# Second halves of two neighbouring experts' outputs in one scatter, in a cross attention and 32-expert feed-forward kernel

**Trace summary.** How to read it: one execution, slowest core, us unless ns; L and a number is a source line. 1 busy time by engine, 2 the same in 40 slices (tenths; PEclk the granted TensorE clock), 3 DMA queues, 4 the chain that set the end, 5 groups by cost and what they waited for, 6 DMA issues and landing times.

```text
span 210.2 us, 2823 instructions
## 1 busy us (share of the span) xinstructions
PE 144.2 (69%) x740; PEld 121.0 (58%) x740; DVE 114.2 (54%) x375; ACT 80.2 (38%) x227; POOL 107.3 (51%) x131
## 2 busy tenths in 40 slices
PE   1245877487963836796699497782897859295682
PEld 0123866376852625685599396661896748274461
DVE  1498999968972403485455452651555464240372
ACT  3324766366553201560454542632435253210002
POOL 5322144777778750046566377274566737477000
PEclk9999999999999996999879969997599999889699
DMA  4999999999999959355687853363435411016996
GB/s 134 341 345 340 338 340 341 365 374 372 370 374 377 379 174 303 103 138 155 163 275 188 247 152 92 102 173 87 128 94 141 125 46 45 18 48 183 344 330 201
DMA packets 42800, 46.49 MB, mean 221 GB/s; under 512 B 4169, under 2 KB 40725, under 8 KB 42780
## 3 DMA queue, kind: packets, MB, share of 16 engines
q1 hardware_dynamic: 37584, 37.17, 57.2%
q0 software_dynamic: 4608, 8.54, 11.7%
q10 hardware_dynamic: 588, 0.53, 0.8%
HBM read 27.95 MB, written 22.45 MB: 240 GB/s over the span
## 4 chain that ended last, share of the span: by engine, by line
PE 31%; issue 16%; another core or an unknown queue 11%; POOL 11%; ACT 11%; DVE 10%; DMA 7%; ACTq 0%; POOLq 0%; DVEq 0%
PE bank L898 14%; PE bank L915 7%; POOL rows_in L345 6%; PE bank L885 4%; ACT xT L479 4%; DMA rows_out<-w_all,pick_idx 3%; DMA w_all<-rows_out 3%; POOL rs L335 2%; DVE S L562 2%; POOL rows_out L361 2%; PE bank L876 2%; PE bank L959 2%; DMA x_all<-in_x_dram 1%; DVE st L522 1%
## 5 line engine op out<-in xcount | busy, mean ns | idle before, releaser
L361 POOL DMA_INDIRECT rows_out<-w_all,pick_idx x64 | 62.7, 980 | 53.7 <-DVE w_all L749 32.7
L898 PE MATMUL bank<-xT,w_all 128*128 128x128 f32 (+2 forms) x256 | 45.3, 324 | 11.5 <-ACT xT L479 10.1
L898 PEld LDWEIGHTS bank<-xT,w_all 128*128 128x128 f32 x256 | 39.5, 207 | 15.2 <-issue 15.0
L345 POOL DMA_INDIRECT rows_in<-n_row,slot_all x32 | 32.2, 1005 | 15.2 <-issue 8.5
L479 ACT ACTIVATE xT<-bank,nws 128x256 f32<-128x256 f32 x64 | 26.7, 472 | 29.6 <-PE bank L885 20.0
L745 DVE TENSOR_TENSOR act_t<-sg,bank 128x256 f32<-128x256 f32 x32 | 13.4, 419 | 44.7 <-ACT sg L484 29.4
L915 PE MATMUL bank<-w_all,act_t 128*128 128x256 f32 x92 | 28.3, 417 | 11.8 <-DVE act_t L745 6.5
L915 PEld LDWEIGHTS bank<-w_all,act_t 128*128 128x128 f32 x92 | 16.6, 202 | 15.4 <-issue 14.4
L484 ACT ACTIVATE sg<-bank 128x256 f32<-128x256 f32 x32 | 12.3, 384 | 33.5 <-PE bank L898 18.9
L749 DVE COPY w_all<-bank 128x512 f32<-128x512 f32 x32 | 22.0, 687 | 4.7 <-issue 1.9
L885 PE MATMUL bank<-ident,xg 128*128 128x128 f32 x92 | 16.4, 290 | 0.0
(11 more groups left out here) (122 smaller groups left out, 214.6 us busy)
## 6 DMA issues: line engine op xcount, KB each, us to landing
w_all<-in_L_ffn_w_dram SPq DMA_DIRECT2D x12, 1024.0 KB, 10.7
rows_in<-xT SPq DMA_DIRECT2D x32, 264.0 KB, 6.8
xg<-rows_in SPq DMA_DIRECT2D x32, 264.0 KB
w_all<-rows_out SPq DMA_DIRECT2D x3, 1024.0 KB, 6.2
rows_out<-w_all,pick_idx POOLq DMA_INDIRECT x64, 6.4
w_all<-rows_out SPq DMA_DIRECT2D x4, 256.0 KB, 4.8
x_all<-in_x_dram SPq DMA_DIRECT2D x1, 768.0 KB, 6.2
v_all<-in_ctx_dram SPq DMA_DIRECT2D x1, 768.0 KB, 7.7
```

The source lines that it names most:

```text
L345: pool.indirect_dma_start(rows_in, bass.IndirectOffsetOnAxis(ap=slot_all[:, b, k:k + 1], axis=0), n_row[:, b, :], None)\
L361: pool.indirect_dma_start(rows_out, bass.IndirectOffsetOnAxis(ap=pick_idx[:, e, a:a + 1], axis=0), yo[e][:, a, :], None, bounds_check=PICK ...
L898: last = nc.tensor.matmul(FG[j][:, a, 0:slots], w13_all[:, expert(e), h, a, :], xT[:, j, h, 0:slots], start=(h == 0), stop=(h == HC - 1))
```

**Starting point.**

- median of three runs: 215.12 us (211.55 to 215.67)
- profiled execution: 212.28 us, its span 210.2 us
- PE busy: 144.2 us, 69%
- VectorE busy: 114.2 us, 54%
- POOL busy: 107.3 us, 51%
- ScalarE busy: 80.2 us, 38%
- mean granted clock of PE: 0.942 of full speed

**Computes.**

```
x = x + wkv(time_decay, time_first, k=layernorm(x), v=ctx)
x = x + ffn(layernorm(x))

# ffn(z), 1024 tokens, 32 experts, 4 of them for each token, room for C = 256 rows in an expert
h    = rmsnorm(z) * norm_w
w, ids = top_k(softmax(h @ gate_w.T), 4);  w = w / sum(w)
buf[e, pos]  = h[token]                     # pos: rank of the token among those of its expert
eo[e]        = (silu(g) * u) @ w2[e]        # g, u: the two halves of buf[e] @ w13[e]
routed[token] = sum over its 4 picks of w * eo[expert, pos]
shared  = silu(h @ sh_gate) * (h @ sh_up) @ sh_down
ffn(z)  = z + routed + shared
```

**Change tried.** In the block of an odd expert the rows now fill from the last of the 1024 rows downward, so that its first 128 rows lie in the upper half of the 256 that are loaded (main(e) is 1 for an odd expert), and those beyond in the lower half, from its end down. An even expert fills as before, its rows beyond 128 going up from the start of the second half. Of two neighbours, an odd expert and the even one that follows it in the loop, the halves that hold the rows beyond 128 (extra(e)) are thus filled from opposite ends, and are put together: ScalarE copies the odd expert's extra half to the even one's place, times `free` (1 where the even expert has no row in the slot, otherwise 0); VectorE adds the even expert's rows times `filled`; the picks are merged likewise. POOL scatters the odd expert's main half, the even one's main half and the joint half: 3 scatters for each of 15 pairs. The last two experts keep two each: 45 + 4 = 49 scatters. If a pair had more than 128 rows in both extra halves together, another path would send the odd one's half by itself; the test for that is added to the one for overfull experts. The first two gathers both wait for the 45 scatters, and store_last issues two DMAs.

```diff
+        def main(e):
+            return e % 2
+
+        def extra(e):
+            return 1 - e % 2
...
-                for e in range(0, E, 2):
-                    sp.dma_start(zv[a * P:(a + 1) * P, e:e + 2, :],
-                                 zeros.rearrange("p (e c) -> p e c", e=2)).then_inc(zeroed[a], 16)
+                for pair in range(0, E // 2, 2):
+                    for o, lo in ((0, a * P), (1, ROWS_E - (a + 1) * P)):
+                        sp.dma_start(zv[lo:lo + P, pair:pair + 2, o, :],
+                                     zeros.rearrange("p (e c) -> p e c", e=2)).then_inc(zeroed[a], 16)
...
             def load_rows(i):
-                first = expert(i) * ROWS_E
+                first = expert(i) * ROWS_E + expert(i) % 2 * (ROWS_E - CAP)
...
             def store_last(m):
                 lo, hi = (E // 2, E) if m == 0 else (0, E // 2)
-                sp.dma_start(last_rows[lo:hi].rearrange("(o e) c -> o e c", o=1),
-                             w13_all[P - 1:P, lo:hi, 1].rearrange("p e a f -> p e (a f)")).then_inc(last_stored[m], 16)
+                for o in range(2):
+                    p, a = (P - 1, 1) if o == 0 else (0, 0)
+                    sp.dma_start(last_rows[lo:hi].rearrange("(g m o) c -> g m o c", g=1, o=2)[:, :, o, :],
+                                 w13_all[p:p + 1, lo + o:hi:2, a].rearrange("p e a f -> p e (a f)")).then_inc(last_stored[m], 16)
...
             for r in range(K):
-                sp.wait_ge(row_out[r], 32 * SETTLED if r == 0 else 32)
                 if r == 0:
-                    sp.wait_ge(s["f_yo"], E)
+                    sp.wait_ge(row_out[0], 16 * EARLY_OUT)
+                    sp.wait_ge(s["f_yo"], 3 * PAIRS + 2)
                     store_last(1)
                     sp.wait_ge(s["fixed"], fixes)
+                if r >= 2:
+                    sp.wait_ge(row_out[r - 1], 32)
...
-            pool.iota(slot0[:, :], [[ROWS_E, E]], base=0, channel_multiplier=0,
+            slot0v = slot0[:, :].rearrange("p (m o) -> p m o", o=2)
+            pool.iota(slot0v[:, :, 0], [[2 * ROWS_E, E // 2]], base=0, channel_multiplier=0,
+                      allow_small_or_imprecise_dtypes=True).then_inc(s["consts"], 1)
+            pool.iota(slot0v[:, :, 1], [[-2 * ROWS_E, E // 2]], base=1 - 2 * ROWS_E, channel_multiplier=0,
...
-            def scatter_out(i, e):
-                pool.wait_ge(s["f_yo"], i + 1)
-                for a in range(2):
-                    pool.indirect_dma_start(rows_out, bass.IndirectOffsetOnAxis(ap=pick_idx[:, e, a:a + 1], axis=0),
-                                            yo[e][:, a, :], None, bounds_check=PICKS - 1, oob_is_err=False)\
-                        .then_inc(row_out[settles(i)], 16)
+            def scatter_out(e, a, settled):
+                pool.indirect_dma_start(rows_out, bass.IndirectOffsetOnAxis(ap=pick_idx[:, e, a:a + 1], axis=0),
+                                        yo[e][:, a, :], None, bounds_check=PICKS - 1, oob_is_err=False)\
+                    .then_inc(settled, 16)
 
             pool.sem_inc(s["fixed"], 1)
 
-            for i in range(E):
-                scatter_out(i, expert(i))
+            for m in range(PAIRS):
+                odd, even = expert(2 * m), expert(2 * m + 1)
+                pool.wait_ge(s["pick_ready"], m + 1)
+                pool.wait_ge(s["f_yo"], 3 * m + 1)
+                scatter_out(odd, main(odd), row_out[0])
+                pool.wait_ge(s["f_yo"], 3 * m + 2)
+                scatter_out(even, main(even), row_out[0])
+                pool.wait_ge(s["f_yo"], 3 * m + 3)
+                scatter_out(even, extra(even), row_out[0])
+            pool.wait_ge(s["pick_ready"], PAIRS + 1)
+            for n, e in enumerate((1, 0)):
+                pool.wait_ge(s["f_yo"], 3 * PAIRS + n + 1)
+                scatter_out(e, main(e), row_out[1 + n])
+                scatter_out(e, extra(e), row_out[1 + n])
...
+            def free_rows(m):
+                odd, even = expert(2 * m), expert(2 * m + 1)
+                act.wait_ge(s["f_yo"], 3 * m + 1)
+                act.wait_ge(s["pick_ready"], m + 1)
+                act.activation(yo[even][:, extra(even), :], yo[odd][:, extra(odd), :], ACT.Copy, scale=free[:, m:m + 1])\
+                    .then_inc(s["f_z"], 1)
+
             rows_to_sbuf(0, 0)
             for e in range(E):
                 if e < E - 1:
                     rows_to_sbuf(e + 1, (e + 1) % 2)
+                if e and e % 2 == 0:
+                    free_rows(e // 2 - 1)
                 silu(e, e % 2)
...
-                    dve.tensor_reduce(slot_all[:, b, :], picked[:, j], AX.X, ALU.add).then_inc(s["slot_ready"], 1)
+                    dve.tensor_reduce(slot_v[:, j, :], picked[:, j], AX.X, ALU.add).then_inc(s["slot_v_done"], 1)
+                    dve.wait_ge(s["slot_v_done"], b + 1)
+                    dve.scalar_tensor_tensor(out=slot_all[:, b, :], in0=slot_v[:, j, :], scalar=-1.0, in1=slot_v[:, j, :],
+                                             op0=ALU.mult, op1=ALU.max).then_inc(s["slot_ready"], 1)
...
+            dve.tensor_copy(odd_pick[:, :, :], n_row[:, :, TAG:TAG + K]).then_inc(s["odd_done"], 1)
+            dve.wait_ge(s["odd_done"], 1)
+            dve.tensor_scalar(odd_pick[:, :, :], odd_pick[:, :, :], 1, None, ALU.bitwise_and).then_inc(s["odd_done"], 1)
             dve.wait_ge(s["beyond_done"], 1)
+            dve.tensor_scalar(mirror[:, :, :], beyond[:, :, :], -2.0, float(ROWS_E - 1), ALU.mult, ALU.add)\
+                .then_inc(s["mirror_done"], 1)
+            dve.wait_ge(s["odd_done"], 2)
+            dve.wait_ge(s["mirror_done"], 1)
+            dve.tensor_tensor(mirror[:, :, :], mirror[:, :, :], odd_pick[:, :, :], ALU.mult).then_inc(s["mirrored_done"], 1)
+            dve.wait_ge(s["mirrored_done"], 1)
+            dve.tensor_tensor(beyond[:, :, :], beyond[:, :, :], mirror[:, :, :], ALU.add).then_inc(s["beyond_done"], 1)
+            dve.tensor_scalar(extras[:, :], TOT[0:1, :], float(-P), 0.0, ALU.add, ALU.max).then_inc(s["extras_done"], 1)
+            dve.wait_ge(s["extras_done"], 1)
+            dve.tensor_reduce(pair_extras[:, :], extras[:, :].rearrange("p (m o) -> p m o", o=2), AX.X, ALU.add)\
+                .then_inc(s["pair_done"], 1)
+            dve.wait_ge(s["pair_done"], 1)
+            dve.tensor_reduce(crowd[:, :], pair_extras[:, 1:E // 2], AX.X, ALU.max).then_inc(s["crowd_done"], 1)
+            dve.wait_ge(s["beyond_done"], 2)
...
+            def picks_of_pair(m):
+                odd, even = expert(2 * m), expert(2 * m + 1)
+                for i, e in ((2 * m, odd), (2 * m + 1, even)):
+                    rows = xg[i % XB]
+                    dve.wait_ge(xg_in[i % XB], 16 * (i // XB + 1))
+                    dve.scalar_tensor_tensor(out=own[:, e], in0=rows[:, :, TAG:TAG + K], scalar=iota_e[:, e:e + 1],
+                                             in1=rows[:, :, PICK:PICK + K], op0=ALU.is_equal, op1=ALU.mult)\
+                        .then_inc(s["own_done"], 1)
+                dve.wait_ge(s["own_done"], 2 * m + 2)
+                dve.tensor_reduce(owned[:, even:even + 2], own[:, even:even + 2], AX.X, ALU.add).then_inc(s["owned_done"], 1)
+                if m < PAIRS:
+                    dve.wait_ge(s["owned_done"], 2 * m + 1)
+                    theirs = owned[:, even, extra(even):extra(even) + 1]
+                    dve.tensor_scalar(filled[:, m:m + 1], theirs, 0.0, None, ALU.not_equal).then_inc(s["filled_done"], 1)
+                    dve.tensor_scalar(free[:, m:m + 1], theirs, 0.0, None, ALU.is_equal).then_inc(s["filled_done"], 1)
+                    dve.wait_ge(s["filled_done"], 2 * m + 2)
+                    dve.scalar_tensor_tensor(out=theirs, in0=owned[:, odd, extra(odd):extra(odd) + 1],
+                                             scalar=free[:, m:m + 1], in1=theirs, op0=ALU.mult, op1=ALU.add)\
+                        .then_inc(s["owned_done"], 1)
+                dve.wait_ge(s["owned_done"], 2 * m + 2 if m < PAIRS else 2 * m + 1)
+                dve.tensor_scalar(pick_idx[:, even:even + 2, :], owned[:, even:even + 2], float(OUTSIDE), None, ALU.add)\
                     .then_inc(s["pick_ready"], 1)
...
-            def rows_out_to_sbuf(e):
-                dve.wait_ge(s["f_y"], e + 1)
-                dve.tensor_copy(yo[expert(e)], FY[e % 2]).then_inc(s["f_yo"], 1)
+            def rows_out_to_sbuf(i):
+                e, m = expert(i), i // 2
+                dve.wait_ge(s["f_y"], i + 1)
+                if i % 2 == 0 or m == PAIRS:
+                    dve.tensor_copy(yo[e], FY[i % 2]).then_inc(s["f_yo"], 1)
+                else:
+                    dve.tensor_copy(yo[e][:, main(e), :], FY[i % 2][:, main(e), :]).then_inc(s["f_yo"], 1)
+                    dve.wait_ge(s["f_z"], m + 1)
+                    dve.scalar_tensor_tensor(out=yo[e][:, extra(e), :], in0=FY[i % 2][:, extra(e), :],
```

(21 more changed lines are left out.)

60 lines of the change are left out of this document (31 added, 29 removed).

**After the run.** Faster: a run takes 7.9% less time than it did.

The changed kernel takes 196.93 us (median of 10 runs, 195.06 to 200.82) against 215.64 us before (10 runs, 211.55 to 219.18): a ratio of 0.921, 95% interval 0.913 to 0.929. Its profiled execution took 195.35 us with a span of 193.6 us. Forecast were 204 us in a range of 195 to 217 us, faster by over 2% with a chance of 0.57. A ratio compares the faster runs of a kernel with the faster runs of the kernel before in the same session, so it is not the quotient of the two medians, while lengths of stages come from one profiled execution of each kernel, some of which lay up to 3% above that kernel's fastest.

What follows compares the result with a forecast made beforehand. The prediction saw an expert loop slowed by late PE signals, with POOL's scatters nearly a second bottleneck. From 212.28 us it took 10 for fewer scatters, added 1.5 (ScalarE) and 0.55 (end): 204 us, range 195 to 217 us.

Steps and rivals of the forecast that it cites:

- late signals: Expert loop: PE's finished results reach ScalarE late, by 4.88 and 1.08 us in the rows read, beside series of POOL scatters.
- The rival of no connection: Expert loop: late PE results have nothing to do with scatters, so nothing is gained; 214.3 us, chance 0.28.
- the silu at 181.59: ScalarE in the loop: starts after 4.88 us idle, though its PE product ended at 176.38; a scatter series ended at 181.48.
- I take 10 us: Expert loop: gain assumed from 15 fewer scatters, between 5.0 us (loss shrinks with their number) and 19.3 us (whole spacings).
- the first rival: Expert loop: series of POOL scatters set the pace everywhere, each missing one giving its whole spacing; 195.0 us, chance 0.14.
- The loss of 21.4 us: Expert loop: the part of the 99.0 us between first and last silu beyond 77.6 us of undisturbed steps and shared passes.
- the step of 2.38 us: Expert loop: distance between silus at 161.21 and 163.59, taken as the undisturbed pace for 31 steps, 73.8 us.
- The prediction's own test: Expert loop: the gain is right if silus, first to last, take 85 to 94 us in place of 99.0.
- Predicted were 1.5 us: ScalarE, even steps: the added copy of 0.56 us less 0.46 us idle shows 0.10 us in each of 15 pairs.
- The slower rival: ScalarE: the added copy costs in full, 8.4 us, and no scatter pays for it; 221.2 us, chance 0.15.
- VectorE and the part before the loop: Added VectorE work and slot operations cost nothing, being covered; without cover 7.5 us and at most 2.3 us.
- the 0.55 us: End of the kernel: added time for storing the last rows by two DMAs in place of one.

Runs made afterwards that it cites:

- b_drop15: Kernel before with 15 scatters of empty second halves left out, nothing else changed; 196.85 us, ratio 0.919.
- b_gap: Kernel before with all 64 scatters and a POOL pause of 0.36 us after each of the 58 early ones; 209.16 us, ratio 0.975.
- a_drop5: Changed kernel with 5 more scatters left out, those of pairs whose joint half is empty; 193.41 us, ratio 0.912.
- a_gap: Changed kernel with a POOL pause of 0.36 us after each of the 45 early scatters; 193.24 us, ratio 0.895.

**Why the prediction came out as it did.**

**The bound that was read.** That late signals from PE stand beside series of scatters, and that the scatters cause them, was the theory of the forecast. It holds: 15 scatters less give the gain without the rest of the change, 15 more take it away, and none at all leave no late signal in the loop. The rival of no connection (214.3 us) falls with that. One of the prediction's signs misled: the forecast was to fail as a whole if the late signals were as many as before, and by the profile's label they are, 9 and 9. That label doesn't follow the loop: in b_drop15 it is 3 pieces of 2.6 us in all with a loop of 82.2 us, in b_gap 22 pieces of 24.7 us with 91.0 us. Nor do late signals always fade when a series ends, as the prediction read it: the silu at 181.59 starts 0.11 us after the end, but the one at 79.52 2.09 us after it, and the one at 121.78 above before it.

Of the rule that was weighed with it, that PE and ScalarE never wait on anyone at SBUF's ports (the Trainium skill, "SBUF - State Buffer", section Who interferes with whom), these runs show only that it doesn't decide the time here; PE indeed went on. Of the kernel before, PE's timeline in the long delay of the earlier trace rows:

```profile
177.36 1.56 PE L898 MATMUL bank<-xT,w_all 128*128 128x192 f32 x8
```

PE starts its next product while the signal of the one that ended at 176.38 is out until 181.59. That its signals come late, and not its work, is what these starts suggest; no run separates the two.

**The size of the gain is the step that failed.** "I take 10 us" stood between 5.0 and 19.3 us; the loop gave 18.2 us. The median of 196.93 us lies in the band of the first rival, scatters that set the pace everywhere (195.0 us, 186 to 199), and the stated range holds it because it took in that rival's value.

Two grounds were given for the low value: POOL itself waited for some 20.5 us, and one silu came in time inside a series, so that a scatter is often outside the chain. A scatter that goes would then often only make POOL wait longer. It did not: in the changed kernel the scatters start within 175.1 - 91.9 = 83.2 us, 48 spacings of 1.285 us are 61.7 us, and POOL waited for 21.5 us, about as long as before. In the kernel with 44 scatters (a_drop5: 94.5 to 172.7, 43 spacings) it is 22.9 us. A scatter that goes thus takes nearly its whole spacing out of the loop, as the rival had it. POOL's scatters in a_drop5, a_gap and b_gap, with the first and the last start:

```profile
L378 POOL DMA_INDIRECT rows_out<-w_all,pick_idx x44: 977/980/996, 94.5 to 172.7; - x44
L379 POOL DMA_INDIRECT rows_out<-w_all,pick_idx x49: 977/981/997, 95.2 to 173.5; - x49
L362 POOL DMA_INDIRECT rows_out<-w_all,pick_idx x64: 977/981/1031, 92.6 to 188.5; - x64
```

The loss of 21.4 us was too small as well: measured without scatters the loop is 67.1 us, so 99.0 - 67.1 = 31.9 us were lost, since the step of 2.38 us is longer than the mean one. But by the share of the scatters even that gives only 31.9 x 15/64 = 7.5 us; it is the waits that were misread. The prediction's own test, 85 to 94 us from the first silu to the last, was missed by 4 us on the good side.

The mechanism of the rival was not quite right either: with pauses of 0.36 us the loop gets shorter although POOL needs more time, and POOL's waits fall to about 7 us with 49 scatters (173.5 - 95.2 = 78.3 us, less 45 distances of 1.50 us and 3 of 1.285 us) and to 2.5 us with 64. So in the kernels without pauses it is POOL's time and its waits together that set the pace, and the waits hang on the scatters' following each other back to back. Why the waits stay near 21 us with 64, 49 and 44 scatters is not shown.

**ScalarE.** Predicted were 1.5 us, in undisturbed pairs of steps 4.8 to 4.9 us. The copy and the silu behind it in the changed kernel:

```profile
161.95 0.38 ACT L517 ACTIVATE sg<-bank 128x256 f32<-128x256 f32 x1
...
165.38 0.51 ACT L531 ACTIVATE w_all<-w_all,free 128x256 f32<-128x256 f32 x1
165.96 0.38 ACT L517 ACTIVATE sg<-bank 128x256 f32<-128x256 f32 x1
```

It takes 0.51 us (0.56 us was the estimate), but the two steps from 161.95 to 165.96 take 4.01 us, and the same two, the 29th and the 30th, take 4.35 us in the kernel without scatters and without this copy (150.50 to 154.85); the kernel that leaves 15 scatters out without merging is no faster beyond the spread of the runs. The slower rival, 8.4 us for these copies, falls.

**VectorE and the part before the loop** were costed at nothing, which holds for the sum: the new small operations end at 74.0 and the next wait is as long as before:

```profile
73.86 0.16 DVE L740 TENSOR_REDUCE slot_max<-beyond 128x1 f32<-128x32 f32 x1
79.96 0.75 DVE L746 TENSOR_TENSOR act_t<-sg,bank 128x256 f32<-128x256 f32 x2 [5.94 <-ACT sg L502]
```

**The end.** The second store costs more than the 0.55 us that were estimated from one store and the gather behind it:

```profile
171.86 1.34 SPq L262 DMA_DIRECT2D last_rows<-w_all  x2
173.25 2.33 SPq L298 DMA_DIRECT2D w_all<-rows_out  x3
```

1.39 us from the first store to the first gather, 0.84 us more than before; the stage from the last silu grew by 1.2 us. What the other 0.4 us are wasn't tried.

**The chances.** Faster got 0.57 and came. The two cases that end there were ordered the wrong way: the bigger gain had 0.14, the moderate one 0.43, and the result lies in the range of the bigger one.

Open is by which path POOL's indirect DMAs hold up PE's signals: these runs show that it takes indirect DMAs from POOL, that it is worst where they follow back to back, and that it isn't a busy POOL, the bytes, the number of indices (in halves without a row) or PE's instruction fetches.

**What to carry to other kernels.**

Where an engine starts late on work that another one has long finished, look at what runs beside the gap, and price the gap against a loop without the suspect and not against a single step, which may be longer than most. A wait of the suspect is no slack as long as the suspect itself may be what causes it. An indirect DMA on GpSimd can cost the loop nearly its whole spacing (1.21 of 1.285 us here, from 64 to 49 of them) although GpSimd also waits: send fewer of them (an empty one cost as much as a full one), and try pauses between those that stay. Here the cost went by their number and not by their indices, so merging paid for the extra work on engines that had slack.

**What the runs showed of the hardware that was not expected.**

- With the back-to-back scatters of the kernel before a silu starts up to 6.5 us after the end of its product, by the profile's ends of products (earlier signals that came late are part of that); without scatters of outputs it is 0.04 us at most. 0.36 us of other POOL work between two scatters brings the longest to 3.4 us; with 0.14 us it is 6.3 us, and the distance of the scatters stays 1.28 us.
- A scatter with 16 indices, all out of bounds, takes 0.86 to 0.88 us and costs the loop as much as one with 128 (0.98 us).
- Rows whose index is out of bounds count as written all the same: with 15 empty scatters less the bytes written to HBM fall from 22.45 to 20.48 MB, which is 15 x 128 rows of 1 KB.
